# Eight cores, LayerNorm, banded attention and an eight-expert FFN by Strassen-Winograd: the order of the side work between the two token passes

### What is the reference?

```python
xn = layernorm(x)                                    # x: (2, 8192, 1024) f32
v = (xn @ W_in.T), split into 8 heads of 128
s = concat_h( probs_h @ v_h ) @ W_out.T              # probs_h[q,k]: Gaussian band of std 1,2,4,8, fixed offset
acc = sum over 8 experts of (silu(xn @ Wg) * (xn @ Wu)) @ Wd     # 1024 -> 4096 -> 1024
g = silu(acc)
out = x + s * g
```

### Which lines change?

It touches only the order of the side work. (1) The load of s for tile f + 4 waits until the product that reads tile f in the same place is done, no longer for tile f's transfer to out. (2) GpSimd does its products of finished tiles straight behind its three h products, ahead of the next weight load and of the sends; the tiles are spread anew: f = 1 one unit later, f = 6 from GpSimd to VectorE and a unit earlier, and the silu of a tile is placed by a column of its own, up to one unit ahead of the product. (3) The token sums go by way of S3: S3 of pass 1 is made at the start of the FFN, S2 in the last U unit of pass 0, and S1 and S4 behind that unit's h sums. (4) The weight sums of two of the four groups of a chunk move one unit ahead: those made after U1 now come after D1, those after U2 after U1. Each tile has an out semaphore of its own.

```diff
 FINALS = []
 _k = AT["D", 0, NQ - 1, 1]
-for _f, (_after, _who, _send) in enumerate([(_k, "V", _k + 1), (_k, "V", _k + 1), (_k + 1, "V", _k + 2),
-                                            (_k + 1, "G", _k + 1), (_k + 2, "G", _k + 2), (_k + 3, "G", _k + 3),
-                                            (_k + 4, "G", _k + 4), (_k + 4, "V", _k + 4)]):
-    FINALS.append((0, ..., _after, _who, _send))
+for _f, (_after, _who, _send, _silu) in enumerate([
+        (_k, "V", _k + 1, _k), (_k + 1, "V", _k + 2, _k), (_k + 2, "V", _k + 3, _k), (_k + 1, "G", _k + 1, _k),
+        (_k + 2, "G", _k + 2, _k + 1), (_k + 3, "G", _k + 3, _k + 2), (_k + 3, "V", _k + 4, _k + 2),
+        (_k + 4, "V", _k + 4, _k + 3)]):
+    FINALS.append((0, ..., _after, _who, _send, _silu))
...
+T_AFTER = {AT["U", 0, 0, _g]: _g + 2 for _g in range(3)}
+for _c in range(1, NP * NQ):
+    _ps, _q = _c // NQ, _c % NQ
+    for _n, _u in enumerate((("U", _ps, _q, 0), ("D", (_c - 1) // NQ, (_c - 1) % NQ, 0),
+                             ("D", (_c - 1) // NQ, (_c - 1) % NQ, 1), ("U", _ps, _q, 1))):
+        if GPC * _c + 1 + _n < NP * NG:
+            T_AFTER[AT[_u]] = GPC * _c + 1 + _n
...
 # pool_program: send, and the loop over the units
-        g.dma_start(m.out_h[r0:r0 + 128, :], m.g_sb[:, t, :], accum_op=ALU.add).then_inc(m.s_out[f % 4], 16)
+        g.dma_start(m.out_h[r0:r0 + 128, :], m.g_sb[:, t, :], accum_op=ALU.add).then_inc(m.s_out[f], 16)
...
                 g.tensor_tensor(m.H(blk, n), m.tmp[:, tg, :], m.tmp[:, tu, :], op=ALU.mult).then_inc(m.s_pl, 1)
+            for f in finals_after(k, "G"):
+                if f < F1:
+                    final_product(f)
             if n + NGU < NP * NG:
                 g.wait_ge(m.s_pr, 14 * (k + 1))
                 load_gu(n + NGU)
...
                 for b in range(4):
-                    g.wait_ge(m.s_out[b], 16 * (unit[3] + 1))
+                    g.wait_ge(m.s_out[4 * unit[3] + b], 16)
...
         for f, t in enumerate(FINALS):
-            if t[3] == k and t[4] == "G":
-                final_product(f)
-            elif t[3] == k and t[4] == "VG":
+            if t[3] == k and t[4] == "VG":
                 final_sum(f)
...
 # sync_program: the loads of s
         if 4 <= f < F1:
-            s.wait_ge(m.s_out[f - 4], 16)
+            if FINALS[f - 4][4] == "G":
+                s.wait_ge(m.s_fg, N_FG[f - 4])
+            else:
+                s.wait_ge(m.s_fv, N_FV[f - 4])
...
 # act_program
         for f, t in enumerate(FINALS):
-            if t[3] == k and f not in (F1, F1 + 1):
+            if t[6] == k and f not in (F1, F1 + 1):
                 final_silu(f, 0)
                 final_silu(f, 1)
...
 # dve_program
     def x_sum(r, ps):
-        a21 = m.xT[:, ps, 0:4, 512:1024]
-        if r == S1:
-            v.tensor_tensor(m.X(S1, ps), a21, m.X(A22, ps), op=ALU.add).then_inc(m.s_xs, 1)
-        elif r == S3:
-            v.wait_ge(m.s_xs, 4 * ps + 1)
-            v.tensor_tensor(m.X(S3, ps), m.X(A11, ps), a21, op=ALU.subtract).then_inc(m.s_xs, 1)
+        if r == S3:
+            v.tensor_tensor(m.X(S3, ps), m.X(A11, ps), m.X(S3, ps), op=ALU.subtract).then_inc(m.s_xs, 1)
         elif r == S2:
             v.wait_ge(m.s_xs, 4 * ps + 1)
-            v.tensor_tensor(m.X(S2, ps), m.X(S1, ps), m.X(A11, ps), op=ALU.subtract).then_inc(m.s_xs, 1)
+            v.tensor_tensor(m.X(S2, ps), m.X(A22, ps), m.X(S3, ps), op=ALU.subtract).then_inc(m.s_xs, 1)
+        elif r == S1:
+            v.wait_ge(m.s_xs, 4 * ps + 2)
+            v.tensor_tensor(m.X(S1, ps), m.X(A11, ps), m.X(S2, ps), op=ALU.add).then_inc(m.s_xs, 1)
...
-    for r in (S1, S3, S2, S4):
+    for r in (S3, S2, S1, S4):
         x_sum(r, 0)
     gu_sums(0)
     gu_sums(1)
+    x_sum(S3, 1)
...
-        if unit[0] == "D" and GPC * chunk(unit) + 5 + unit[3] < NP * NG:
-            gu_sums(GPC * chunk(unit) + 5 + unit[3])
...
-            if turn:
-                v.wait_ge(m.s_pr, 14 * k + 10)
-                x_sum((S1, S3, S2)[i], 1)
-        if turn:
-            v.wait_ge(m.s_pr, 14 * (k + 1))
-            x_sum(S4, 1)
+            if turn and i == 0:
+                v.wait_ge(m.s_pr, 14 * k + 6)
+                x_sum(S2, 1)
...
             v.tensor_tensor(m.H(S4, n), m.H(A12, n), m.H(S2, n), op=ALU.subtract).then_inc(m.s_hc, 1)
-            if n + 2 < NP * NG and (n == 0 or unit[3] in (1, 2)):
-                gu_sums(n + 2)
+            if turn:
+                x_sum(S1, 1)
+                x_sum(S4, 1)
+            if k in T_AFTER:
+                gu_sums(T_AFTER[k])
...
                     v.tensor_tensor(y, y, m.a(k, x), op=ALU.add).then_inc(m.s_af, 1)
+            if k in T_AFTER:
+                gu_sums(T_AFTER[k])
```

More of the change, by code:

```diff
@@ L79 @@
 _k = AT["D", 0, NQ - 1, 1]
-for _f, (_after, _who, _send) in enumerate([(_k, "V", _k + 1), (_k, "V", _k + 1), (_k + 1, "V", _k + 2),
-                                            (_k + 1, "G", _k + 1), (_k + 2, "G", _k + 2), (_k + 3, "G", _k + 3),
-                                            (_k + 4, "G", _k + 4), (_k + 4, "V", _k + 4)]):
-    FINALS.append((0, 2 * (_f // 4) + _f % 2 + 4 * (_f % 4 // 2), AT["D", 0, NQ - 1, _f // 4], _after, _who, _send))
+for _f, (_after, _who, _send, _silu) in enumerate([
+        (_k, "V", _k + 1, _k), (_k + 1, "V", _k + 2, _k), (_k + 2, "V", _k + 3, _k), (_k + 1, "G", _k + 1, _k),
+        (_k + 2, "G", _k + 2, _k + 1), (_k + 3, "G", _k + 3, _k + 2), (_k + 3, "V", _k + 4, _k + 2),
+        (_k + 4, "V", _k + 4, _k + 3)]):
+    FINALS.append((0, 2 * (_f // 4) + _f % 2 + 4 * (_f % 4 // 2), AT["D", 0, NQ - 1, _f // 4], _after, _who, _send,
+                   _silu))
 _k = AT["D", NP - 1, NQ - 1, 1]
 for _f, _who in enumerate(["VG", "VG", "VG", "VG", "VG", "VP", "VP", "VP"]):
-    FINALS.append((1, 2 * (_f // 4) + _f % 2 + 4 * (_f % 4 // 2), AT["D", 1, NQ - 1, _f // 4], _k, _who, None))
+    FINALS.append((1, 2 * (_f // 4) + _f % 2 + 4 * (_f % 4 // 2), AT["D", 1, NQ - 1, _f // 4], _k, _who, None, _k))
 F1 = 8
@@ L188, in send @@
     def send(f):
-        ps, t, _, _, who, _ = FINALS[f]
+        ps, t, _, _, who, _, _ = FINALS[f]
         r0 = 1024 * ps + 128 * t
@@ L277, in sync_program @@
         if 4 <= f < F1:
-            s.wait_ge(m.s_out[f - 4], 16)
+            if FINALS[f - 4][4] == "G":
+                s.wait_ge(m.s_fg, N_FG[f - 4])
+            else:
+                s.wait_ge(m.s_fv, N_FV[f - 4])
         elif f == F1:
-            for b in range(4):
-                s.wait_ge(m.s_out[b], 32)
+            for b in range(F1):
+                s.wait_ge(m.s_out[b], 16)
         elif f >= F1 + 2:
@@ L296, in store @@
                 s.wait_ge(m.s_fv, N_FV[f] - (halves - 1 - i))
-            s.dma_start(m.out_h[r0:r0 + 128, cols], m.g_sb[:, t, cols]).then_inc(m.s_out[4], 16)
+            s.dma_start(m.out_h[r0:r0 + 128, cols], m.g_sb[:, t, cols]).then_inc(m.s_out[8], 16)
     for f, halves in ((8, 1), (9, 1), (10, 1), (11, 1), (13, 1), (12, 2), (14, 2), (15, 2)):
         store(f, halves)
-    for b in range(4):
-        s.wait_ge(m.s_out[b], 32)
-    s.wait_ge(m.s_out[4], 16 * 11)
+    for b in range(F1):
+        s.wait_ge(m.s_out[b], 16)
+    s.wait_ge(m.s_out[8], 16 * 11)
 def act_program(nc, m):
@@ L448, in x_sum @@
     def x_sum(r, ps):
-        a21 = m.xT[:, ps, 0:4, 512:1024]
-        if r == S1:
-            v.tensor_tensor(m.X(S1, ps), a21, m.X(A22, ps), op=ALU.add).then_inc(m.s_xs, 1)
-        elif r == S3:
-            v.wait_ge(m.s_xs, 4 * ps + 1)
-            v.tensor_tensor(m.X(S3, ps), m.X(A11, ps), a21, op=ALU.subtract).then_inc(m.s_xs, 1)
+        if r == S3:
+            v.tensor_tensor(m.X(S3, ps), m.X(A11, ps), m.X(S3, ps), op=ALU.subtract).then_inc(m.s_xs, 1)
         elif r == S2:
             v.wait_ge(m.s_xs, 4 * ps + 1)
-            v.tensor_tensor(m.X(S2, ps), m.X(S1, ps), m.X(A11, ps), op=ALU.subtract).then_inc(m.s_xs, 1)
+            v.tensor_tensor(m.X(S2, ps), m.X(A22, ps), m.X(S3, ps), op=ALU.subtract).then_inc(m.s_xs, 1)
+        elif r == S1:
+            v.wait_ge(m.s_xs, 4 * ps + 2)
+            v.tensor_tensor(m.X(S1, ps), m.X(A11, ps), m.X(S2, ps), op=ALU.add).then_inc(m.s_xs, 1)
         else:
-            v.wait_ge(m.s_xs, 4 * ps + 3)
+            v.wait_ge(m.s_xs, 4 * ps + 2)
             v.tensor_tensor(m.X(S4, ps), m.X(A12, ps), m.X(S2, ps), op=ALU.subtract).then_inc(m.s_xs, 1)
@@ L566, in dve_program @@
                 for b in range(4):
-                    v.wait_ge(m.s_out[b], 16 * (unit[3] + 1))
+                    v.wait_ge(m.s_out[4 * unit[3] + b], 16)
             for x in range(2):
@@ L651, in pe_program @@
                 if unit[0] == "U" and ra >= S1:
-                    p.wait_ge(m.s_xs, 4 * unit[1] + {S1: 1, S3: 2, S2: 3, S4: 4}[ra])
+                    p.wait_ge(m.s_xs, 4 * unit[1] + {S3: 1, S2: 2, S1: 3, S4: 4}[ra])
                 elif unit[0] == "D" and ra >= S1:
@@ L808, in build_program @@
         m.s_fl = [sem(f"s_fl{i}") for i in range(12)]
```

(2 more changed lines are left out.)

### What did one profiled run look like?

How to read it: one execution, slowest core, us unless ns; L and a number is a source line. 1 busy time by engine, 2 the same in 40 slices (tenths; PEclk the granted TensorE clock), 3 DMA queues, 4 the chain that set the end, 5 groups by cost and what they waited for, 6 DMA issues and landing times.

```text
span 4900.4 us, 82424 instructions; the slowest of 8 cores (4840.0 to 4900.4 us)
## 1 busy us (share of the span) xinstructions
PE 4849.4 (99%) x22432; PEld 2201.1 (45%) x22432; DVE 3417.1 (70%) x5264; ACT 2105.7 (43%) x3480; POOL 2246.7 (46%) x2088
## 2 busy tenths in 40 slices
PE   8999999999999999999998999999999999999998
PEld 4444444444444444444443444444444444444443
DVE  4357777777677777767776777777767777777777
ACT  4334444444444444444444444444444444444444
POOL 0134444544544444454454544444454444454445
PEclk8889999999999999999999999999999999999999
DMA  6545566556556546556557445445445444544544
GB/s 135 123 71 91 91 104 99 85 85 95 87 78 97 89 78 99 88 79 94 87 100 150 87 78 98 90 77 99 87 80 93 88 86 86 95 87 78 95 88 120
DMA packets 86222, 455.15 MB, mean 93 GB/s; under 512 B 9632, under 2 KB 9632, under 8 KB 52768
## 3 DMA queue, kind: packets, MB, share of 16 engines
q0 software_dynamic: 75600, 411.08, 51.0%
q1 hardware_dynamic: 10192, 38.80, 2.3%
HBM read 839.91 MB, written 20.97 MB: 176 GB/s over the span
## 4 chain that ended last, share of the span: by engine, by line
PE 98%; DMA 1%; DVE 0%; issue 0%; POOL 0%; ACT 0%; SPq 0%; DVEq 0%; POOLq 0%; ACTq 0%
PE psum L691 95%; PE psum L638 1%; PE psum L606 1%; DMA out<-g_sb 0%; PE psum L624 0%; DMA gu_sb<-x 0%; DMA xnT<-s_spill 0%; PE psum L609 0%; PE psum L592 0%; DVE tmp L534 0%; POOL h_sb L221 0%; DVE g_sb L510 0%; POOL g_sb L186 0%; DVE g_sb L505 0%; DVE stat L424 0%
## 5 line engine op out<-in xcount | busy, mean ns | idle before, releaser
L534 DVE TENSOR_TENSOR tmp<-tmp,psum 128x512 f32<-128x512 f32 x2298 | 1550.7, 687 | 913.4 <-PE psum L691 908.5
L402 ACT ACTIVATE tmp<-psum 128x512 f32<-128x512 f32 x2304 | 1375.0, 598 | 1658.6 <-PE psum L691 1653.8
L691 PE MATMUL psum<-xnT,gu_sb 128*128 128x512 f16 x8192 | 1908.3, 381 | 0.0
L221 POOL TENSOR_TENSOR h_sb<-tmp 128x512 bf16<-128x512 f32 x768 | 972.8, 1272 | 1764.3 <-DVE tmp L534 1250.9
L691 PE MATMUL psum<-wd_sb,h_sb 128*128 128x512 bf16 x7168 | 1564.8, 380 | 1.2 <-DVE h_sb L555 0.7
L691 PE MATMUL psum<-x_sums,gu_sb 128*128 128x512 f16 x6144 | 1463.4, 381 | 14.9 <-ACT tmp L402 11.8
L691 PEld LDWEIGHTS psum<-xnT,gu_sb 128*128 128x128 bf16 x8192 | 805.0, 98 | 978.1 <-issue 46.4
L243 POOL TENSOR_TENSOR g_sb<-g_sb,tmp 128x512 f32<-128x512 f32 x744 | 945.9, 1302 | 623.4 <-DVE tmp L534 623.0
L691 PEld LDWEIGHTS psum<-wd_sb,h_sb 128*128 128x128 bf16 x7168 | 703.0, 98 | 852.8 <-issue 25.4
L691 PEld LDWEIGHTS psum<-x_sums,gu_sb 128*128 128x128 bf16 x6144 | 603.3, 98 | 749.8 <-issue 53.4
L408 ACT ACTIVATE tmp<-tmp 128x512 f32<-128x512 f32 x768 | 485.2, 632 | 879.5 <-DVE tmp L534 879.5
(11 more groups left out here) (74 smaller groups left out, 1048.4 us busy)
## 6 DMA issues: line engine op xcount, KB each, us to landing
gu_sb<-wgu POOLq DMA_DIRECT2D x256, 1024.0 KB, 10.4
wd_sb<-wd POOLq DMA_DIRECT2D x256, 512.0 KB, 11.6
gu_sb<-x SPq DMA_DIRECT2D x22, 512.0 KB, 4.1
s_spill<-h_sb SPq DMA_DIRECT2D x16, 512.0 KB, 2.6
xnT<-s_spill SPq DMA_DIRECT2D x12, 512.0 KB, 7.4
out<-x SPq DMA_DIRECT2D x8, 512.0 KB, 5.6
out<-g_sb POOLq DMA_DIRECT2D x8, 512.0 KB, 14.2
out<-g_sb SPq DMA_DIRECT2D x5, 512.0 KB, 2.9
```

The source lines that it names most:

```text
L221: g.tensor_tensor(m.H(blk, n), m.tmp[:, tg, :], m.tmp[:, tu, :], op=ALU.mult).then_inc(m.s_pl, 1)
L402: a.activation(m.tmp[:, 2 * i + x, :], bank(k, x), AF.Copy).then_inc(m.s_sn, 1)
L534: v.tensor_tensor(t, t, bank(k, x), op=ALU.add).then_inc(m.s_c, 1)
L691: inst = p.matmul(out, lhs, rhs, start=(start and kt == 0), stop=(kt == 3), skip_group_check=True)
```

### What were the times without the change?

| | us |
|---|---|
| median of the timed runs | 4845.59 |
| profiled execution, its own time | 4901.39 |
| its span (core 3, the slowest) | 4900.4 |
| spans of cores 4 to 7 in it | 4840.0 to 4842.2 |
| TensorE matmul busy | 4849.4 (99%) |
| VectorE busy | 3417.1 (70%) |
| ScalarE busy | 2105.7 (43%) |
| GpSimd busy | 2246.7 (46%) |

### What was expected?

The prediction took TensorE, busy for 99% of the span, to bound the kernel. 4845.6 - 11.8 - 1.3, with up to 1 us back or away, gave 4833.0 us, 0.26% less, between 4829.0 and 4840.0 us.

### Did it help?

New time over old: 0.9943, so faster.

The medians over all runs are 4871.11 us before and 4849.8 us after, and the ratio is 0.9943 (95% interval 0.992 to 0.9965). That ratio says more than the kernel gained: it still holds six runs of the kernel before at 4869.8 to 4871.3 us and one of after at 4867.3 us.

The account below looks back on a forecast made before the run.

Parts of the forecast that it names:

- What TensorE waited for: Between the passes: all the change can give back, one wait of 11.8 us and five short ones, 3.6 us together.
- The long wait: TensorE's wait between the passes on ScalarE's copy to tmp, behind a store, load and product: all 11.8 us removed.
- The sum, 11.8 + 1.3 us: Wait on ScalarE's tmp plus two short waits on VectorE's adds, between the passes, taken off 4845.6 us to give 4833.0.
- the earlier load would bring the long wait's whole worth by itself: Between the passes: s of tile 4 lands near 2575 us, ahead of GpSimd's need near 2582, removing 11.8 us.
- the moved weight sums slack that changes nothing: In every chunk other than at the change of pass, the moved weight sums have slack and change nothing.
- the wait of 1.35 us: TensorE's short wait near 2580 us, which may stay because GpSimd's product starts right on VectorE's h sums.
- The press of GpSimd's product on VectorE: Between the passes: GpSimd's product overlaps VectorE's h sums and can stretch them; 1 to 3 us kept for such waits.
- two short waits, 1.3 us: Between the passes, behind token sums of 1.22 us wedged between VectorE's adds: should go, about 1.3 us.
- VectorE standing for a late s: Strongest way to slower: tile 6's load lands late, VectorE's adds stand behind it, some 4850 us; slower by over 2%: 0.01.

### Why was the prediction right on the way, and wrong on the sum and on what carried it?

**The outcome.** Between the two token passes TensorE stood 9.3 to 11.8 us, by core, for one chain: a tile's accumulating store to DRAM (17.94 us), the load of s for a later tile into the same place (13.43 us), GpSimd's product of it, and behind that ScalarE's copies. The change cuts the time by 15.1 us (4844.9 to 4829.8 us at full clock), because s is loaded as soon as its place is read and because the work of VectorE and GpSimd in the next units is moved so that the product, now on time, does not make a new wait. Neither half does it alone: the earlier load alone brought 8.2 us (4837.9 us), and the rest of the change without it cost some 19 us (4865.0 us).

**What TensorE waited for was the thing to look at: right.** It was busy for 99% of the span, and all that the change could give back were the waits between the passes. No other stretch moved the time: the waits on VectorE's gu_sb in the start-up, for one, are 13.8 to 15.5 us before and 14.5 to 15.3 us after.

**The long wait would go wholly: right.** No core waits long on ScalarE's tmp after the change (0.8 us at most), and with the load of s put back behind the store in the full change TensorE waits 27.7 us in one piece on the slowest core, 4865.0 us.

**The sum, 11.8 + 1.3 us: too small, the failed step.** It took a wait as its own length and put the clock behind it at nothing. On the core that was profiled the clock granted behind the wait was 0.50 of full speed, 1.2 GHz and not 2.4, and the 16 matmuls that followed took 6.25 us in place of 3.45: 2.8 us, and 2.4 us on average over the eight cores. With it the account closes. On average over the cores the kernel before lost 14.6 us to its waits between the passes (10.8 of them in the long one) and 2.4 us to the half clock, and the kernel after loses 1.4 and 0.2 us; the difference, before rounding, is 15.3 us, and 15.1 us were measured. By the waits alone it would be 13.1 us. The Trainium skill, page "TensorE: Matmul & The Clock Gate", section "Part 1: The HAM clock gate", states that the array falls to 1.2 GHz when it has idled and must be busy for a while before it gets 2.4 GHz back; this trace agrees, with 0.50 over the end of the wait and the first 14 matmuls behind it, and 0.99 from 2616 us on; but not every wait of 3 us brought it here, as the last section shows.

**That the earlier load would bring the long wait's whole worth by itself: wrong as an explanation.** The prediction gave all of it to that part, and called the moved weight sums slack that changes nothing. Alone, that part moved GpSimd's product of tile 4 onto VectorE's h sums of an earlier unit, where it made one of them last 4.01 us, and ahead of the next adds stood four weight sums (2.8 us) and two wd sums (2.5 us). TensorE waited 4.07 us there and again lost 2.8 us at half clock on the core read, so 6.9 us went back. Moving the weight sums out of that unit was worth 3.2 us on top of the earlier load (4834.4 us), and 2.6 us when taken out of the full change (4833.4 us). GpSimd's new order and the new spread of tiles together brought 2.5 us: with the earlier load and the new token sums alone the kernel took 4836.1 us, and 4833.4 us with those two as well. They took away the wait of 1.35 us that the prediction thought might stay; neither was run without the other. In all other chunks the moved sums changed nothing for TensorE, which has no wait there.

**The press of GpSimd's product on VectorE: seen, mis-sized.** The prediction kept 1 to 3 us for waits from it. In the full change the product starts with the first h sum, two h sums last 1.29 and 1.31 us in place of 0.42, and the wait behind them is 0.25 us. The Trainium skill, page "SBUF — State Buffer", section "Who interferes with whom", states that a VectorE instruction with two SBUF inputs contends with a GpSimd instruction that reads SBUF, over a shared port pair that is an exclusive lock. The trace agrees in that the h sums that meet no GpSimd work last 0.42 us and the stretched ones end 0.2 to 0.3 us after a product of GpSimd; with the earlier load alone, one sum of 4.01 us outlasted two products in a row, while in the full change each product stretched one sum.

**The token sums would take away two short waits, 1.3 us: right in the time, half right in the waits.** With them alone the kernel took 4844.7 us against 4846.1 us, 1.4 us less, but in the trace only the wait of 0.69 us is gone. The one of 0.57 us stayed in every kernel that had only the token sums or only the weight sums moved, and went where both were. So the agreement of 1.3 and 1.4 us is in part luck, and the weight sums have a share in this wait too.

**VectorE standing for a late s: right in kind, small in size.** It was named, for tile 6, as the way to slower. It came true for that tile (1.73 us on one core, 0.51 us on another, none on a third), and costs the slowest core a wait of 2.36 us and some 1.7 us at half clock behind it. With the load put back behind the store it is the 27.7 us above, and the time 4865.0 us, where the prediction put a late s at some 4850 us.

**The range, 4829.0 to 4840.0 us: like against like it held, at its lower end** (4829.8 us, forecast 4833.0; 15.1 us taken off, forecast 12.6). The median over all runs, 4849.8 us, lies outside, and the ratio of 0.9943 is about twice the forecast change. What lies between them is clock and not kernel, as far as the record goes: only nine of the eighteen runs after had the full clock, and the median fell between the slowest of them (4832.3 us) and the next run (4867.3 us, with a mean clock of 0.989 on its slowest core). In the profiled execution of the kernel before the windows show a granted clock of 0.81 from 121 to 363 us on core 3 and 1.00 on core 7, under the same program; why the clock was lower there no run shows. Nothing in the forecast allowed for it.

### What carries over to other kernels?

When a wait goes, follow the work that it held up to where it now runs, and ask what stands in that engine's list between it and the next thing that the bottleneck needs: here half of a 13 us gain was lost again to a new wait one unit on, until four small sums and GpSimd's products were moved. Price a wait of TensorE as its length and the slow clock behind it, read from the matmuls that follow. A load that reuses a place has to wait for the reader of the place, not for what is done with the result; and it should be on no list where a late arrival stops other work.

### What did the runs show of the hardware that was not expected?

- The slow stretch behind a TensorE wait cost 1.5 to 2.9 us behind 9.3 to 11.8 us of waiting (kernel before, eight cores) and 2.4 to 2.8 us behind 4.1 us (earlier load alone, eight cores). Behind waits of 3.02 to 3.04 us, with the weight sums put back, it cost 1.7 us on four cores and nothing on the other four; behind 2.36 us some 1.7 us, and behind 1.35 to 1.57 us nothing that the matmuls show. So its price does not follow from the length of the wait alone.
- A VectorE sum of two bf16 operands beside a GpSimd product of f32 took 1.29 to 4.01 us in place of 0.42. In every chunk the weight sums after D units now meet GpSimd's adds to g_sb: the mean of the second one rose from 897 ns to 1105 ns, and VectorE's busy time from 3417.1 to 3511.6 us (3411.0 us with the weight sums put back), with no wait of TensorE there. In the page after:

```profile
L484 DVE TENSOR_TENSOR gu_sb<-gu_sb 128x1024 bf16<-128x1024 bf16 x256 | 283.0, 1105 | 26.7
```
